# Banded attention with experts: loops over batch pairs written out, and first scores as 64 x 96 products in two output groups

## The chip, the cores and the metric

The kernel runs on one core of a Trainium2 chip. The metric is device time in microseconds (us), taken as the median of several runs. The core has five engines that run side by side and meet at semaphores: TensorE (PE, its weight loads shown as PEld), VectorE (DVE), ScalarE (ACT), GpSimd (POOL) and SyncE (SP), which issues most DMA transfers here.

## What is computed

Input x holds 32 sequences of 256 tokens of width 128. After a layer norm, the result is x plus a windowed attention (16 heads of width 8, each token sees itself and the 31 before it) plus a top-1 mixture of 16 experts and a shared expert. Cut to what matters:

```python
xn = _layernorm(x, axis=-1)
x = x + attention(xn) + ffn(xn)
# attention, B=32, T=256, 16 heads of width 8, W=32
scores = jnp.einsum('bhqd,bhkd->bhqk', Q, K) / scale
allowed = (col <= row) & (row - col < W)
scores = jnp.where(allowed[None, None], scores, -jnp.inf)
attn = jax.nn.softmax(scores, axis=-1)
out = jnp.einsum('bhqk,bhkd->bhqd', attn, V)
# ffn: top-1 of 16 experts, plus a shared one
scores = jax.nn.sigmoid(logits) * mask
gate_up = jnp.einsum('eth,ehf->etf', masked_inputs, gate_up_proj)
shared = jax.nn.silu(x @ w_gate.T) * (x @ w_up.T) @ w_down.T
out = shared + expert_out.sum(axis=0)
```

## The kernel before

The program has three stages. A **prologue** (to about 88 us) loads x in 16 chunks, normalises and transposes it, and computes router logits, the first Q and K, and the first scores of batches 0 and 1. The **attention stage** (88 to about 580 us) works on 32 batches of one sequence, n = 0 to 31, in 16 pairs. The **expert stage** (580 us to the end) runs 80 tiles of sorted tokens through their experts.

Softmax needs the maximum of each query's row. The kernel computes the scores twice. The *first scores* (`first_scores`, L777 on TensorE) put queries on the partitions of the output, so that a reduction on VectorE (`take_first`, L1117) gives each query's maximum. The negated maxima are split in three bf16 parts (`split_max`, L1126 to L1129), transposed (`turn_max`, L851), copied (ACT, L614) and written by a DMA (L403) as extra rows of `stack`, the operand that holds Q and K. The *second scores* (L790) then give keys by queries with the maximum already subtracted. ScalarE takes their exponential (L640) from two banks in turn, and `add_values` (L811) multiplies with V.

A batch has 16 items j. At each one TensorE issues two second-score products, which wait for the exponential of item j - 2. After each odd j come `add_values` for the two items before, and, for j = 1, 3, 5, 7, one unit of first scores of batch n + 2. Between them lie the uses of two shared banks at fixed j: `turn` (j = 3, L822, transposes the attention output), `back` (j = 6, L829, which waits for DVE's `normalise`, L1137 and L1139), `sum` (j = 8, L838 and L841), `max` (j = 10, L851); in even batches `v` (L756) and `q`, `k` (L750, after j = 12 and 14); in odd batches `gate` and `up` (L763). DVE's queue follows the same j by hand: in odd batches it begins with `split` (j = 0, L1003 to L1005, six operations on Q and K), then the maximum of unit 0, `take_gate` (L1155) and `take_up` (L1161), the maximum of unit 1, `normalise`, and so on.

A unit of first scores before covers one half of the queries (`side`) and 8 heads: for each head four products of 32 queries by 64 keys, one into each group of 32 output partitions, 32 products in all, filling a bank of 512 columns. There are four units a batch and two banks (`first_bank`). A unit waits on `max_taken`, so that the maximum of the unit two before it has been read:

```python
step.wait(pe, max_taken, UNITS * n + unit - 1, 2 * UNITS)
last = nc.tensor.matmul(first_bank[unit % 2][blk * WINDOW:(blk + 1) * WINDOW, k * BAND:(k + 1) * BAND],
                        stack[n % SLOTS][0:ROWS_Q, h, 0, q0:q0 + WINDOW],
                        stack[n % SLOTS][0:ROWS_Q, h, 1, k0:k0 + BAND], start=True, stop=True)
```

SP's queue, per pair, loads xnT (L386), writes six Q and K parts of a later batch into `stack` (L398, reading the single buffer `parts`), then a row of maxima, six parts of the next batch, the finished rows of x (L412), and a row of maxima. ScalarE may overwrite `parts` with the next Q (L607) only when those transfers have landed.

On every engine but POOL the pairs are run by `over_pairs`: pairs 0, 1, 14 and 15 are written out, and pairs 2 to 13 run as six turns of a hardware loop that holds two pairs. Inside the loop a semaphore is compared with a register, computed ahead of the wait (L139).

```python
for i in (0, 1):
    emit(i, Step())
with eng.Fori(0, 6) as turn:
    for i in (2, 3):
        emit(i, Step(turn * 2))
for i in (14, 15):
    emit(i, Step())
```

Of the kernel before, what the change touches and what calls it, by code (L numbers as in the profile page):

```python
# [70 lines left out]
UNITS = 4  # L71
# [52 lines left out]
SHARED_PER_PAIR = 16  # L124


class Step:


    def __init__(self, ahead=None):  # L130
        self.ahead = ahead

    def value(self, at_ref, per_pair):
        return at_ref if self.ahead is None else at_ref + self.ahead * per_pair

    def wait(self, eng, sem, at_ref, per_pair):

        if self.ahead is not None or at_ref > 0:
            eng.wait_ge(sem, self.value(at_ref, per_pair))  # L139


class Count:


    def __init__(self, eng, sem):
        self.eng, self.sem, self.n, self.extra = eng, sem, 0, None

# [13 lines left out]

    def enter(self, turn, per_turn):
        self.extra, self.start, self.per_turn = turn * per_turn, self.n, per_turn

    def leave(self, turns):
        assert self.n - self.start == self.per_turn, (self.n - self.start, self.per_turn)
        self.n, self.extra = self.start + turns * self.per_turn, None


def build(nc, x, wq, bq, wk, bk, wv, bv, wo, bo, wr, wgu, wdn, wg, wu, wd, cst, mask_q, mask_k, tok, out):  # L170
    ctx = ExitStack()
    with ctx:
# [107 lines left out]
        prepared, waits_passed = sem("prepared"), sem("waits_passed")  # L280
# [34 lines left out]
        def wait_last(eng, sems, uses, step):  # L315
# [6 lines left out]
            for b, at in last.items():  # L322
                step.wait(eng, sems[b], at, SHARED_PER_PAIR // 2)

# [17 lines left out]
        def over_pairs(eng, emit, count=None, per_turn=0):  # L342

            for i in (0, 1):
                emit(i, Step())
            with eng.Fori(0, 6) as turn:
                if count:
                    count.enter(turn, per_turn)
                for i in (2, 3):
                    emit(i, Step(turn * 2))  # L350
            if count:
                count.leave(6)
            for i in (14, 15):
                emit(i, Step())
# [5 lines left out]

        def pass_wait(eng):

            eng.sem_inc(waits_passed, 1)
# [7 lines left out]
        def _(sp):  # L371
# [8 lines left out]
            def load_xnT(i, step):  # L380

                if i >= 2:
                    shared_wait_out(sp, [("up", i - 2, 1)], step)
                    pass_wait(sp)
# [916 lines left out]
```

## Time and profile before

| | us |
|---|---|
| median of 3 runs | 747.2 (745.56 to 748.89) |
| profiled execution, own time | 750.24 |
| its span, first to last instruction | 748.4 |
| PE busy | 624.5 (83%) |
| PEld busy | 410.1 (55%) |
| DVE busy | 395.9 (53%) |
| ACT busy | 388.8 (52%) |
| POOL busy | 311.4 (42%) |

Matmuls overlap, so PE's busy time is not the time that its work needs; start times of neighbouring instructions tell that better. "Idle" is the time that an engine stood still ahead of an instruction, with what ended it. A step of a loop has the same line whatever turn it is in. `issue` as a releaser means that the profile shows nothing that the engine waited for.

### The profile page before, as it was taken

To read this page: it belongs to the slowest core of one execution; us is meant where nothing else is said; L and a number is where in the kernel's file an instruction comes from. 1 tells how busy PE (TensorE), PEld (TensorE's weight loads), DVE (VectorE), ACT (ScalarE), POOL (GpSimd) and SP (SyncE) were. 2 spreads that over 40 slices of the span, in tenths; PEclk is the share of its full clock that TensorE was granted. 3 is DMA by queue.
4 is the path that set the end of the run, shared out by engine and by line. 5 is a ranking of instruction groups with operands and counts; after the bars stand their busy time and mean duration, and the time that the engine had idled before them with its cause. 6 is when DMAs were issued, how large, how long until landed. Compare 5 with 4: busy or idle time off the path is not lost.

```text
span 748.4 us, 24847 instructions
## 1 busy us (share of the span) xinstructions
PE 624.5 (83%) x9044; PEld 410.1 (55%) x9044; DVE 395.9 (53%) x1000; ACT 388.8 (52%) x1042; POOL 311.4 (42%) x351
## 2 busy tenths in 40 slices
PE   3768869889769996995997799699999899999970
PEld 2657526556446655563664566455755566665540
DVE  4671667966436552662645366355641366665540
ACT  3665244556436563663654466366557355555530
POOL 4653000148704241450523123043030388888885
PEclk9855679999889998997999899899999899999995
DMA  9553288255552643545264243433513155555530
GB/s 257 170 127 114 57 185 191 50 108 110 151 108 66 120 119 60 135 107 107 73 128 111 44 101 72 93 67 75 102 41 74 20 72 73 71 67 70 70 38 0
DMA packets 113457, 71.23 MB, mean 95 GB/s; under 512 B 9728, under 2 KB 106624, under 8 KB 113344
## 3 DMA queue, kind: packets, MB, share of 16 engines
q1 hardware_dynamic: 82512, 43.69, 27.9%
q0 software_dynamic: 15696, 15.10, 12.0%
q10 hardware_dynamic: 15136, 10.78, 5.5%
q8 instruction: 89, 1.46, 0.8%
q14 instruction: 24, 0.20, 0.1%
HBM read 21.26 MB, written 23.36 MB: 60 GB/s over the span
## 4 chain that ended last, share of the span: by engine, by line
PE 48%; issue 9%; DMA 9%; DVE 5%; POOL 3%; ACT 2%; SPq 2%; POOLq 0%; ACTq 0%; DVEq 0%
PE bank L811 8%; PE bank L790 8%; PE bank L763 7%; PE bank L959 6%; DMA stack<-parts 4%; DMA out<-stack 4%; PE bank L841 3%; PE bank L777 3%; PE bank L948 3%; POOL out L550 3%; SPq L398 2%; PE bank L838 2%; PE bank L756 2%; PE bank L941 1%; DVE neg_max L1117 1%
## 5 line engine op out<-in xcount | busy, mean ns | idle before, releaser
L640 ACT ACTIVATE probs<-bank 128x320 f32<-128x320 f32 (+1 forms) x512 | 194.6, 411 | 180.2 <-PE bank L790 175.1
L790 PE MATMUL bank<-stack 123*128 123x160 bf16 (+1 forms) x1024 | 137.0, 234 | 49.8 <-issue 32.4
L520 POOL TENSOR_TENSOR x_res<-x_res,bo_sb 128x512 f32<-128x512 f32 x16 | 21.3, 1329 | 327.4 <-DVE x_res L1148 327.4
L790 PEld LDWEIGHTS bank<-stack 123*128 123x128 bf16 x1024 | 78.5, 100 | 144.0 <-issue 80.5
L1117 DVE TENSOR_REDUCE neg_max<-bank 128x8 f32<-128x512 f32 x128 | 87.6, 688 | 109.8 <-PE bank L777 106.6
L550 POOL DMA_INDIRECT out<-stack x80 | 124.5, 1556 | 27.1 <-issue 17.1
L811 PE MATMUL bank<-probs,v_sb 128*18 128x160 f32 (+1 forms) x2048 | 116.9, 300 | 3.6 <-issue 3.5
L959 PE MATMUL bank<-gu_sb,stack 128*128 x160 | 82.8, 600 | 0.2 <-ACT stack L696 0.2
L512 POOL DMA_INDIRECT sorted_keep<-send,slot x64 | 67.1, 1049 | 27.5 <-issue 14.6
L777 PE MATMUL bank<-stack 120*32 120x64 bf16 x4096 | 62.6, 201 | 1.9 <-issue 1.1
L777 PEld LDWEIGHTS bank<-stack 120*32 120x32 bf16 x4096 | 59.5, 101 | 6.7 <-issue 1.6
L704 ACT ACTIVATE stack<-bank 128x256 f32<-128x256 f32 x80 | 30.7, 384 | 48.0 <-PE bank L959 48.0
L811 PEld LDWEIGHTS bank<-probs,v_sb 128*18 128x18 f32 x2048 | 35.0, 97 | 35.9 <-issue 7.3
L1227 DVE SCALAR_TENSOR_TENSOR stack<-stack,bank 128x256 f32<-128x256 f32 x80 | 33.4, 418 | 32.4 <-ACT stack L704 32.3
L948 PE MATMUL bank<-dn_sb,stack 128*128 x320 | 50.1, 279 | 0.1
L941 PEld LDWEIGHTS bank<-cst_sb,stack 128*128 128x128 f32 x160 | 18.2, 140 | 53.2 <-DVE stack L1230 52.2
L1003 DVE TENSOR_TENSOR q<-q,parts 128x512 f32<-128x512 f32 x15 | 10.4, 696 | 64.5 <-ACT q L608 64.5
L1155 DVE SCALAR_TENSOR_TENSOR gated<-th,bank 128x512 f32<-128x512 f32 x32 | 21.8, 682 | 40.3 <-ACT th L632 36.5
L948 PEld LDWEIGHTS bank<-dn_sb,stack 128*128 128x128 f32 x320 | 41.8, 190 | 0.6 <-issue 0.3
L841 PE MATMUL bank<-wd_sb,hT 128*128 128x128 f32 x256 | 39.9, 280 | 0.0
L763 PE MATMUL bank<-xnT,wg_sb 128*128 128x512 f32 x64 | 38.1, 680 | 1.4 <-DVE x_res L1148 1.4
L763 PE MATMUL bank<-xnT,wu_sb 128*128 128x512 f32 x64 | 38.1, 678 | 0.0
(131 smaller groups left out, 1005.9 us busy)
## 6 DMA issues: line engine op xcount, KB each, us to landing
stack<-parts SPq DMA_DIRECT2D x180, 128.0 KB
sorted_keep<-blank ACTq DMA_DIRECT2D x10, 528.0 KB, 8.2
stack<-sorted_keep SPq DMA_DIRECT2D x80, 66.0 KB, 2.0
x_res<-in_x SPq DMA_DIRECT2D x16, 256.0 KB, 5.0
xnT_keep<-dn_sb ACTq DMA_DIRECT2D x16, 256.0 KB, 3.3
xnT<-xnT_keep SPq DMA_DIRECT2D x16, 256.0 KB
gu_sb<-in_wgu POOLq DMA_DIRECT2D x16, 256.0 KB
out<-x_res SPq DMA_DIRECT2D x15, 256.0 KB, 6.2
```

The lines of the kernel that those rows point to most:

```text
L512: nc.gpsimd.indirect_dma_start(sorted_dram, bass.IndirectOffsetOnAxis(slot[:, t:t + 1].bitcast(U32), 0), send[:, b, k, :], None, bounds_ch ...
L550: nc.gpsimd.indirect_dma_start(out, bass.IndirectOffsetOnAxis(ring[:, s % RING, D:D + 1].bitcast(U32), 0), e_y[:, s % 8, :], None, bounds_ ...
L640: act.activation(probs[:, j % 4, :, 0:width], second_bank[j % 2][:, :].rearrange("p (u w) -> p u w", u=2)[:, :, 0:width], ACT.Exp).then_in ...
L763: nc.tensor.matmul(shared_bank[b][:, :], w[:, f * P:(f + 1) * P], xnT[i % 2][:, :], start=True, stop=True).then_inc(shared_out[b], 1)
L777: last = nc.tensor.matmul(first_bank[unit % 2][blk * WINDOW:(blk + 1) * WINDOW, k * BAND:(k + 1) * BAND], stack[n % SLOTS][0:ROWS_Q, h, 0, ...
L790: last = nc.tensor.matmul(second_bank[j % 2][:, u * 256:u * 256 + width], stack[n % SLOTS][0:ROWS_K, h, 1, k0:k0 + P], stack[n % SLOTS][0: ...
L811: last = nc.tensor.matmul(att_bank[n % 2][row:row + 2 * (DH + 1), col:col + width], values[:, place * (DH + 1):(place + 2) * (DH + 1)], pr ...
L841: last = nc.tensor.matmul(into, hT[:, i % 2, f, at:at + P], wd_sb[:, f * D:(f + 1) * D], start=False, stop=(f == 1))
L948: last = nc.tensor.matmul(shared_bank[s % 2][:, 0:D], e_hT[:, s % 2, f * P:(f + 1) * P], dn_sb[:, bass.ds(experts[s] * (2 * D) + f * D, D) ...
L959: nc.tensor.matmul(first_bank[s % 2][:, :], rowT[:, s % 2, :], gu_sb[:, bass.ds(experts[s] * (2 * F), 2 * F)], start=True, stop=True).then ...
L1117: nc.vector.tensor_reduce(neg_max[:, n % 2, side, GROUPS * half:GROUPS * (half + 1)], first_bank[unit % 2][:, :].rearrange("p (h w) -> p h ...
L1227: nc.vector.scalar_tensor_tensor(e_gated[:, s % 2, :], e_th[:, s % 2, :], 1.0, first_bank[s % 2][:, 0:F], ALU.add, ALU.mult).then_inc(e_ga ...
```

## The change

`over_pairs` now writes all 16 pairs out, on PE, ACT, DVE and SP: no loop, no registers in waits, no computed addresses. The first scores are cut in another way. A product now covers 64 queries by 96 keys (the 64 of their own and the 32 before them), into one of two groups of 64 output partitions. A unit covers `side` and 4 heads, 8 products, 384 columns of a bank; there are eight units a batch, and two of them, into the two banks, stand where one stood. DVE takes two maxima of 384 columns where it took one of 512.

```diff
@@ -33,7 +33,8 @@
 P = 128
 BATCHES, SEQ, D = 32, 256, 128
 HEADS, DH, WINDOW = 16, 8, 32
-BAND = 2 * WINDOW
+HALF = 2 * WINDOW
+BAND = HALF + WINDOW
 EXPERTS, F = 16, 256
 GROUPS = HEADS // 2
 SLOTS = 4
...
@@ -68,7 +69,8 @@
 QUADS = ITEMS // 2
 
 
-UNITS = 4
+UNITS = 8
+UNIT_HEADS = HEADS * 2 // UNITS
 MAX_LEAD = 2
 
 
...
 SHARED = shared_bank_order()
-SHARED_PER_PAIR = 16
 
 
 class Step:
 
 
-    def __init__(self, ahead=None):
-        self.ahead = ahead
-
-    def value(self, at_ref, per_pair):
-        return at_ref if self.ahead is None else at_ref + self.ahead * per_pair
-
-    def wait(self, eng, sem, at_ref, per_pair):
-
-        if self.ahead is not None or at_ref > 0:
-            eng.wait_ge(sem, self.value(at_ref, per_pair))
+    def wait(self, eng, sem, at):
+
+        if at > 0:
+            eng.wait_ge(sem, at)
...
 
     def __init__(self, eng, sem):
-        self.eng, self.sem, self.n, self.extra = eng, sem, 0, None
+        self.eng, self.sem, self.n = eng, sem, 0
 
     def link(self, ins):
 
         ins.then_inc(self.sem, 1)
         self.n += 1
-        self.eng.wait_ge(self.sem, self.n if self.extra is None else self.extra + self.n)
+        self.eng.wait_ge(self.sem, self.n)
...
-        def over_pairs(eng, emit, count=None, per_turn=0):
-
-            for i in (0, 1):
-                emit(i, Step())
-            with eng.Fori(0, 6) as turn:
-                if count:
-                    count.enter(turn, per_turn)
-                for i in (2, 3):
-                    emit(i, Step(turn * 2))
-            if count:
-                count.leave(6)
-            for i in (14, 15):
-                emit(i, Step())
+        def over_pairs(emit):
+
+            for i in range(PAIRS):
+                emit(i, plain)
 
         def over_sorted(emit):
 
...
                                  start=True, stop=True).then_inc(shared_out[b], 1)
 
             def first_scores(n, unit, step):
-                side, half = divmod(unit, 2)
+                side, part = divmod(unit, UNITS // 2)
                 if unit == 0:
-                    step.wait(pe, stack_loaded[n % SLOTS], 96 * (n // SLOTS + 1), 48)
-
-                step.wait(pe, max_taken, UNITS * n + unit - 1, 2 * UNITS)
-                for k in range(GROUPS):
-                    h = GROUPS * half + k
-                    for blk in range(P // WINDOW):
-                        q0 = side * P + blk * WINDOW
+                    step.wait(pe, stack_loaded[n % SLOTS], 96 * (n // SLOTS + 1))
+
+                step.wait(pe, max_taken, UNITS * n + unit - 1)
+                for k in range(UNIT_HEADS):
+                    h = UNIT_HEADS * part + k
+                    for half in range(2):
+                        q0 = side * P + half * HALF
                         k0 = max(0, q0 - WINDOW)
-                        last = nc.tensor.matmul(first_bank[unit % 2][blk * WINDOW:(blk + 1) * WINDOW, k * BAND:(k + 1) * BAND],
-                                                stack[n % SLOTS][0:ROWS_Q, h, 0, q0:q0 + WINDOW],
+                        last = nc.tensor.matmul(first_bank[unit % 2][half * HALF:(half + 1) * HALF, k * BAND:(k + 1) * BAND],
+                                                stack[n % SLOTS][0:ROWS_Q, h, 0, q0:q0 + HALF],
                                                 stack[n % SLOTS][0:ROWS_Q, h, 1, k0:k0 + BAND], start=True, stop=True)
...
@@ -902,8 +867,9 @@
                             add_values(n, j // 2 - 1, step)
                         elif n >= 1:
                             add_values(n - 1, QUADS - 1, step)
-                        if j // 2 < UNITS and n + MAX_LEAD < BATCHES:
-                            first_scores(n + MAX_LEAD, j // 2, step)
+                        if j < UNITS and n + MAX_LEAD < BATCHES:
+                            for unit in (j - 1, j):
+                                first_scores(n + MAX_LEAD, unit, step)
                     for use in shared_uses_after(n, j):
                         shared_use(*use, step)
 
...
@@ -1109,18 +1074,18 @@
 
             def take_first(n, unit, step):
 
-                side, half = divmod(unit, 2)
-                step.wait(dve, first_out, UNITS * n + unit + 1, 2 * UNITS)
+                side, part = divmod(unit, UNITS // 2)
+                step.wait(dve, first_out, UNITS * n + unit + 1)
                 if unit == 0:
 
-                    step.wait(dve, max_split, n - 1, 2)
-                nc.vector.tensor_reduce(neg_max[:, n % 2, side, GROUPS * half:GROUPS * (half + 1)],
-                                        first_bank[unit % 2][:, :].rearrange("p (h w) -> p h w", w=BAND),
+                    step.wait(dve, max_split, n - 1)
+                nc.vector.tensor_reduce(neg_max[:, n % 2, side, UNIT_HEADS * part:UNIT_HEADS * (part + 1)],
+                                        first_bank[unit % 2][:, 0:UNIT_HEADS * BAND].rearrange("p (h w) -> p h w", w=BAND),
                                         AX.X, ALU.max, negate=True).then_inc(max_taken, 1)
...
@@ -1162,9 +1127,10 @@
 
             def batch(n, i, step):
                 for j in range(ITEMS):
-                    if j % 2 == 1 and j // 2 < UNITS and n + MAX_LEAD < BATCHES:
-                        take_first(n + MAX_LEAD, j // 2, step)
-                        if j // 2 == UNITS - 1:
+                    if j % 2 == 1 and j < UNITS and n + MAX_LEAD < BATCHES:
+                        for unit in (j - 1, j):
+                            take_first(n + MAX_LEAD, unit, step)
+                        if j == UNITS - 1:
                             split_max(n + MAX_LEAD, step)
                     if n >= 1 and j == 4:
                         normalise(n - 1, step)
```

On PE, the end of the loop's body before (the last items of an odd batch, then the branch; L790 are second scores, L811 `add_values`, L777 first scores, and what follows the branch in this list is written-out pair 14).

```order
L139 REGISTER_ALU
L790 MATMUL bank<-stack 128x128 x2
L811 MATMUL bank<-probs,v_sb 18x160 x4
L346 REGISTER_ALU
L346 COMPARE_AND_BRANCH
L790 MATMUL bank<-stack 128x160 x4
L811 MATMUL bank<-probs,v_sb 18x128 x4
L777 MATMUL bank<-stack 32x64 x32
```

And now, at the end of an odd batch (L757 are second scores, L778 `add_values`, L744 first scores).

```order
L757 MATMUL bank<-stack 128x128 x4
L778 MATMUL bank<-probs,v_sb 18x160 x4
L757 MATMUL bank<-stack 128x160 x4
L778 MATMUL bank<-probs,v_sb 18x128 x4
L744 MATMUL bank<-stack 64x96 x16
```

The branch is gone between two batches, and 16 products stand where 32 stood.

On PE again, with the waits, one place of first scores between `add_values` and second scores: before

```order
L811 MATMUL bank<-probs,v_sb 18x128 x3
L777 MATMUL bank<-stack 32x64 [waits max_taken]
L777 MATMUL bank<-stack 32x64 x31
```

and now

```order
L778 MATMUL bank<-probs,v_sb 18x160 x3
L744 MATMUL bank<-stack 64x96 [waits max_taken]
L744 MATMUL bank<-stack 64x96 x7
L744 MATMUL bank<-stack 64x96 [waits max_taken]
L744 MATMUL bank<-stack 64x96 x7
```

The place has two waits for DVE. The first is for the reduction of the unit two before, which stood four items earlier and now stands two items earlier.

On DVE, the start of an odd batch, from the end of `split` to `normalise`: before

```order
L1005 TENSOR_TENSOR parts<-k,parts 128x512
L139 REGISTER_ALU
L1117 TENSOR_REDUCE neg_max<-bank 128x8
L139 REGISTER_ALU
L1155 SCALAR_TENSOR_TENSOR gated<-th,bank 128x512
L1161 SCALAR_TENSOR_TENSOR hT<-gated,bank 128x512
L139 REGISTER_ALU
L1117 TENSOR_REDUCE neg_max<-bank 128x8
L1137 RECIPROCAL recip<-bank 128x32
L1139 TENSOR_TENSOR att_n<-bank,recip 128x256
```

and now

```order
L970 TENSOR_TENSOR parts<-k,parts 128x512
L1082 TENSOR_REDUCE neg_max<-bank 128x4 x2
L1120 SCALAR_TENSOR_TENSOR gated<-th,bank 128x512
L1126 SCALAR_TENSOR_TENSOR hT<-gated,bank 128x512
L1082 TENSOR_REDUCE neg_max<-bank 128x4 x2
L1102 RECIPROCAL recip<-bank 128x32
L1104 TENSOR_TENSOR att_n<-bank,recip 128x256
L1082 TENSOR_REDUCE neg_max<-bank 128x4 x4
```

Two reductions stand at each place of one, ahead of the gate, of `take_up` and of `normalise`.

## Rows read from the trace of the kernel before

**Rows 1.** The page's part 2: granted TensorE clock in tenths of full speed, 40 slices of 18.7 us.
```profile
PEclk9855679999889998997999899899999899999995
```

**Rows 2.** The page's part 5: first scores and their maxima, busy us, mean ns, idle.
```profile
L1117 DVE TENSOR_REDUCE neg_max<-bank 128x8 f32<-128x512 f32 x128 | 87.6, 688 | 109.8 <-PE bank L777 106.6
...
L777 PE MATMUL bank<-stack 120*32 120x64 bf16 x4096 | 62.6, 201 | 1.9 <-issue 1.1
```

**Rows 3.** Waits over the whole span: us in total, times, longest us.
```profile
PE bank L790 <- issue: 32.4, 5, 7.8
...
ACT parts L607 <- DMA stack<-parts: 15.0, 6, 5.7
```

**Rows 4.** Timeline of PE at 217 us: start us, us, line, operation, count, idle before.
```profile
216.62 0.47 PE L811 MATMUL bank<-probs,v_sb 128*18 128x160 f32 x8
223.09 0.69 PE L790 MATMUL bank<-stack 123*128 123x160 bf16 x4 [6.00 <-issue]
```

**Rows 5.** Timeline of SP's queue, one load of xnT for each pair.
```profile
216.73 0.35 SPq L386 DMA_DIRECT2D xnT<-xnT_keep  x1
...
251.20 0.36 SPq L386 DMA_DIRECT2D xnT<-xnT_keep  x1
...
280.00 0.35 SPq L386 DMA_DIRECT2D xnT<-xnT_keep  x1
...
315.27 0.36 SPq L386 DMA_DIRECT2D xnT<-xnT_keep  x1
...
342.64 0.35 SPq L386 DMA_DIRECT2D xnT<-xnT_keep  x1
...
379.83 0.36 SPq L386 DMA_DIRECT2D xnT<-xnT_keep  x1
...
408.72 0.35 SPq L386 DMA_DIRECT2D xnT<-xnT_keep  x1
...
444.85 0.36 SPq L386 DMA_DIRECT2D xnT<-xnT_keep  x1
...
472.47 0.35 SPq L386 DMA_DIRECT2D xnT<-xnT_keep  x1
...
507.25 0.36 SPq L386 DMA_DIRECT2D xnT<-xnT_keep  x1
```

**Rows 6.** Timeline of PE around one unit of first scores at 210 us.
```profile
209.63 0.28 PE L790 MATMUL bank<-stack 123*128 123x128 bf16 x2
209.83 0.47 PE L811 MATMUL bank<-probs,v_sb 128*18 128x160 f32 x8
210.12 0.46 PE L777 MATMUL bank<-stack 120*32 120x64 bf16 x32
210.50 0.31 PE L790 MATMUL bank<-stack 123*128 123x160 bf16 x2
```

**Rows 7.** Timeline of PEld in the prologue: eight loads of 128 fp32 columns.
```profile
29.05 0.97 PEld L738 LDWEIGHTS bank<-wr_sb,dn_sb 128*128 128x128 f32 x8
```

**Rows 8.** Maxima: four in a row (timeline), and one longer reduction (groups by line).
```profile
65.12 2.71 DVE L1117 TENSOR_REDUCE neg_max<-bank 128x8 f32<-128x512 f32 x4 [9.22 <-PE bank L777]
...
L1045 DVE TENSOR_REDUCE gu_sb<-gu_sb 128x64 f32<-128x1024 f32 x1 | 1.2, 1212 | 0.0
```

**Rows 9.** Timeline of DVE early in an odd batch (it began at 365.81 us).
```profile
368.89 0.68 DVE L1117 TENSOR_REDUCE neg_max<-bank 128x8 f32<-128x512 f32 x1
369.49 0.67 DVE L1155 SCALAR_TENSOR_TENSOR gated<-th,bank 128x512 f32<-128x512 f32 x1
```

**Rows 10.** Timeline of PE in the same batch.
```profile
369.32 0.46 PE L777 MATMUL bank<-stack 120*32 120x64 bf16 x32
370.29 0.65 PE L822 MATMUL bank<-cst_sb,att 128*128 128x128 f32 x4 [0.51 <-DVE gated L1155]
...
371.38 0.46 PE L777 MATMUL bank<-stack 120*32 120x64 bf16 x32
...
372.35 0.41 PE L829 MATMUL bank<-cst_sb,att_n 128*128 128x128 f32 x2 [0.30 <-DVE att_n L1139]
```

More of the change, by code:

```diff
@@ L390, in stack_parts @@
                 i, half = n // 2, (n % 2) * SEQ
-                step.wait(sp, parts_made, 2 * i + 2, 2)
-                pass_wait(sp)
+                step.wait(sp, parts_made, 2 * i + 2)
                 if n >= SLOTS:
-                    step.wait(sp, second_out, ITEMS * (n - SLOTS + 1), 2 * ITEMS)
-                    pass_wait(sp)
+                    step.wait(sp, second_out, ITEMS * (n - SLOTS + 1))
                 for row, q_part, k_part in zip(PART_ROWS, Q_PARTS, K_PARTS):
-                    both = parts_of(n // 2 if step.ahead is None else 1)[:, q_part:3 + k_part + 1:3 + k_part - q_part, half:half + SEQ]
+                    both = parts_of(n // 2)[:, q_part:3 + k_part + 1:3 + k_part - q_part, half:half + SEQ]
                     sp.dma_start(stack[n % SLOTS][row, :, :, :].rearrange("p h c n -> p (h c n)"), both).then_inc(stack_loaded[n % SLOTS], 16)
@@ L440, in pair @@
                     stack_max(2 * i + 3, step)
-            over_pairs(sp, pair)
+            over_pairs(pair)
             sp.wait_ge(second_out, ITEMS * (BATCHES - 1))
@@ L685, in pair @@
                 batch(2 * i + 1, i, step)
-            over_pairs(act, pair)
+            over_pairs(pair)
             take_att(BATCHES - 1, plain)
@@ L742, in project_first @@
             def project_first(what, i):
-                b = shared_open(pe, (what, i, 0), Step())
+                b = shared_open(pe, (what, i, 0), plain)
                 nc.tensor.matmul(shared_bank[b][:, :], (wq_sb if what == "q" else wk_sb)[:, :], chunkT[i][:, :],
@@ L818, in turn @@
                 b = shared_open(pe, ("turn", n, 0), step)
-                step.wait(pe, att_taken, n + 1, 2)
+                step.wait(pe, att_taken, n + 1)
                 for qt in range(2):
@@ L912, in pair @@
                 batch(2 * i + 1, i, step)
-            over_pairs(pe, pair)
+            over_pairs(pair)
             add_values(BATCHES - 1, QUADS - 1, plain)
@@ L994, in take_stats @@
                 last.then_inc(moments_done, 1)
-            plain = Step()
             def split(i, step):
-                parts = parts_of(i if step.ahead is None else 1)
+                parts = parts_of(i)
                 for k, full in enumerate((q32, k32)):
@@ L1217, in pair @@
                 batch(2 * i + 1, i, step)
-            over_pairs(dve, pair, own, 2 * (2 * 3 + 4))
+            over_pairs(pair)
             normalise(BATCHES - 1, plain)
```

67 lines of the change are left out of this document (25 added, 42 removed).

## The prediction

> **What bounds the kernel now.** I read five views. The span by slices shows the clock: TensorE is granted 0.9 to 1.0 of full speed in the attention stage, with single slices at 0.7 to 0.8 [rows 1]. The waits name one thing that is no work: five times, 32.4 us together, TensorE stood before a second-score product with nothing that the profile shows to wait for [rows 3]. The timeline places the first at 217.09 us, between `add_values` and the first product of a batch [rows 4]. That is where the loop's body ends, and a loop of six turns goes back five times. The timeline of SP's queue gives what such a place costs in all, because SP loads xnT once a pair. The nine intervals in [rows 5] alternate: with a branch in them 34.47, 35.27, 37.19, 36.13 and 34.78 us (mean 35.57), without one 28.80, 27.37, 28.89 and 27.62 us (mean 28.17).
>
> Between branches TensorE sets the pace in the first half of each batch, and VectorE follows closely. In [rows 10] two of TensorE's steps end waits for VectorE: the transposes of `turn` wait 0.51 us for the gate, those of `back` 0.30 us for `att_n`. So I cost the new first scores on both queues.
>
> **The loop written out.** Five intervals fall from 35.57 to 28.17 us: 5 x 7.40 = **37.0 us less**. This holds the standstill (32.4 us) and the slow start behind it, when products run at the lower clock: the first four after the pause took 0.69 us [rows 4], the first two of another batch 0.31 us [rows 6]. It also holds what becomes late next. The plain pairs are those in which SP's transfers of `parts` land hardly in time, and their waits are in the 28.17. The registers that are computed ahead of waits go too; they run on the sequencer beside the array, and I take nothing for them (at most 2 us, 24 batches by the 0.09 us that a batch inside the loop starts later; no gain is the other end).
>
> **First scores on TensorE.** In [rows 6] one unit holds TensorE from 210.12 to 210.50 us, 0.38 us. At 2.4 GHz its 32 products of 64 columns in four groups side by side stream 32 x 64 / 4 / 2.4 = 0.213 us, which leaves 0.17 us for the turnover at its end. The new place has 16 products of 96 columns in two groups: 16 x 96 / 2 / 2.4 = 0.320 us. There are fewer products but more columns a group, since half as many groups run together. One more turnover may come: from the second scores (128 wide) to `add_values` (groups of 32) is 209.63 to 209.83 us, 0.20 us, for 2 x 128 / 2.4 = 0.107 us of stream, so 0.09 us is lost; from `add_values` to the first scores, both in groups of 32, 0.29 us pass for 8 x 160 x 2 / 4 / 2.4 = 0.267 us of fp32 stream, so almost nothing. Afterwards the groups differ there as well (32 against 64). I take 0.32 + 0.17 + 0.09 = 0.58 us against 0.38 us, +0.20 us. 4,096 products [rows 2] are 128 units, 8 of them in the prologue, so 120 places: **+24 us**. Without the extra turnover it is +0.107 x 120 = 13 us, the lower bound.
>
> TensorEngine Tiling (Array Packing) of the Trainium skill, section Key Properties, says that a change of tiling mode drains the engine while a change of tile does not. By that rule the 0.09 us is paid and the place is +0.20 us; were groups of 64 and 32 one mode, +0.11 us.
>
> The stationary operand now has 64 columns. Eight loads of 128 fp32 columns took 0.97 us with the last one's own length in it, about 0.11 us apart [rows 7], which is 0.87 ns a column, or 56 ns for 64 columns; a product streams 96 / 2.4 = 40 ns in its group. If bf16 loads at that pace, the load sets the time: 8 x 56 = 0.45 us instead of 0.32 us, +0.33 us a place, +39 us in all. If bf16 takes half of fp32, as its products do, 28 ns is hidden. I take the second. The old 32-column loads can't decide it: 28 ns against 27 ns of stream.
>
> TensorE: Matmul & The Clock Gate of the Trainium skill, section LDWEIGHTS, gives the time of a load as its columns divided by 1.2 per ns, whatever the rows. That would be 53 ns for 64 columns, and it speaks against this change; the sum would be that of the 56 ns case.
>
> **The maxima on VectorE.** Four in a row took 2.71 us, 0.68 us each; 1,024 elements take 1.212 us against 0.688 us for 512, which is 1.02 ns an element [rows 2, 8]. A maximum of 384 is then 0.68 - 0.13 = 0.55 us, and a place needs 1.10 us instead of 0.68 us, +0.42 us, +50 us of work for VectorE over 120 places. Its total is 53% busy, so the question is where it comes late. In an odd batch `split` holds VectorE until 368.89 us [rows 9], and behind it are queued the maxima, the gate, `take_up` and `normalise`. Replayed with the new numbers: maxima until 369.99 us. The place on TensorE that began at 369.32 us now begins at 369.52 us; its second unit could start at 369.78 us and waits until 370.1 us. The gate follows at 369.99 us and ends at 370.66 us, so `turn` starts at 370.8 us against 370.29 us [rows 10]. `take_up` ends at 371.38 us, the next two maxima at 371.93 and 372.48 us. The place of 371.38 us begins at 371.9 us and its second unit waits from 372.15 to 372.6 us; TensorE is now 1.1 us late. `normalise` ends at 373.3 us and `back` starts 1.05 us after its old 372.35 us. With the last place that is 1.3 us a batch, 0.5 us more than 4 x 0.20. Even batches have no `split`, and in the same replay each maximum is ready within 0.1 us: 0.8 us, no stall. The 15 odd batches add 15 x 0.5 = **+7.5 us**.
>
> **What is given back.** ScalarE waited six times for the transfers of `parts`, 15.0 us, before Q could overwrite them [rows 3]. The transfers start with the pair, so a longer even batch meets a shorter wait: up to 0.8 us in each of six pairs, 4.8 us, and about 1 us for the pairs that the loop's pause spared. I take **-6 us**; nothing at all is the other end.
>
> **Prologue.** There eight maxima follow one another twice, 8 x 0.55 = 4.4 us against 2.71 us, and TensorE waits for them: 2 x 1.65 = **+3.3 us**.
>
> **The sum:** -37.0 + 24 + 7.5 - 6 + 3.3 = -8.2 us. The profiled execution took 750.24 us, so 742.0 us on its own time; that is 3.04 us above the median of the runs, and 747.2 - 8.2 gives **739 us**.
>
> **Rivals.** *Light.* No extra turnover, and VectorE keeps up: -37.0 + 13 - 6 + 3.3 is -27 us, 720 us; with the stalls of the replay -19 us, 728 us. For it: four groups stream without a gap from `add_values` on. Against it: the replay has little room, since TensorE already waits for VectorE twice in [rows 10]. *Heavy loads.* The 56 ns case: 39 instead of 24 us, with the stalls down to 3 us as TensorE is slower itself, +2 us, 749 us.
>
> *Code fetch, slower than before.* The pause at the branch can be read as code that takes 6 us to arrive (the trace names no cause). Written out, every stretch of code is new. If TensorE stood still for 1.3 us in each of 16 pairs, 21 us would come on top: 760 us. It ends above the old time from 12 us, 0.75 us a pair. Against it: pairs 0, 1, 14 and 15 are written out already, and all five pauses on `issue` above 5 us belong to the branch [rows 3]. Runtime: NRT & Kernel Launch of the Trainium skill, section Instruction fetch mechanics, also speaks against it: fetching runs ahead in sequence, and a taken branch breaks it. *No overlap.* If two groups of 64 don't run side by side, a place streams 16 x 40 ns = 0.64 us: 0.54 us more a place than before, 65 us in all, +25 us on the sum: 772 us. Against it: the four groups of 32 do overlap, 32 products in less than 0.46 us [rows 6].
>
> **How the numbers follow.** Chances: the forecast 0.45, light 0.22, heavy loads 0.14, code fetch 0.12, no overlap 0.07. Half a per cent, 3.7 us, is about what a measurement of this kernel can tell from no change. The forecast's own spread is some 8 us to both sides; 0.37 of its 0.45 is beyond 3.7 us of gain, and with light and a little of heavy loads faster has 0.60. Slower takes code fetch, no overlap and 0.03 of heavy loads, 0.22, and 0.18 is left between. The range 721 to 759 us leaves out half of light at its low end, no overlap, and the worst of code fetch.
>
> **What would show it.** Right: no idle of 5 us or more on TensorE between 150 and 550 us, and intervals of SP's xnT loads near 30 us all through. Places of first scores 0.58 us apart from what follows; 0.49 us would be light, 0.7 us heavy loads, 0.9 us no overlap. New waits of first scores for `neg_max` of 0.3 to 0.5 us in odd batches and hardly any in even ones. ScalarE's wait before L607 smaller. The forecast is wrong if pauses on `issue` of over 1 us recur outside the prologue, or if VectorE's queue makes TensorE wait in even batches too.

## The result and the profile after

The changed kernel took **723.4 us** (median of 4 runs, 722.16 to 725.3) against 747.0 us (745.56 to 748.89, 4 runs) for the kernel before: ratio 0.9685, 95% interval 0.9653 to 0.9717. The forecast was 739 us. Its sign held and 723.4 us is inside its range, but 23.6 us were won where it said 8.2 us: sizes were wrong, and the runs below find out which.

The page of the changed kernel (profiled execution 722.73 us):

```profile
span 720.9 us, 19357 instructions
...
PE 640.1 (89%) x6996; PEld 401.2 (56%) x6996; DVE 435.4 (60%) x1128; ACT 387.2 (54%) x1042; POOL 312.5 (43%) x351
...
PEclk9655598999999999999999999999999999999995
...
L1082 DVE TENSOR_REDUCE neg_max<-bank 128x4 f32<-128x384 f32 x256 | 130.4, 551 | 55.1 <-PE bank L744 54.2
```

TensorE is busy for 15.6 us more, and the whole is shorter: the time came out of standstill. The granted clock hardly dips in the attention stage any more [rows 1]: there it was 0.98 on average against 0.94. The maxima hold VectorE for 42.8 us more [rows 2].

The waits of the changed kernel (total us, times, longest):

```profile
PEld bank L744 <- DVE neg_max L1082: 25.0, 88, 1.4
...
ACT parts L575 <- DMA stack<-parts: 9.3, 3, 4.4
...
PE bank L744 <- DVE neg_max L1082: 3.8, 9, 1.1
```

No row of PE on `issue` like that of [rows 3] is left. ScalarE's wait for the transfers of `parts` fell from 15.0 to 9.3 us. The large wait of PEld hurts little: it is the load of the next unit's first weights that waits, and the array behind it is mostly still at work. In batches that nothing else disturbs, only the third place of an odd one is stretched by it (below, 0.81 us instead of 0.53 us). These 0.28 us are the wait for `neg_max` that the forecast wanted to see at 0.3 to 0.5 us, in odd batches and hardly in even ones.

A place of first scores in an even batch (timeline of PE: start, length), to be laid beside [rows 6]:

```profile
288.07 0.47 PE L778 MATMUL bank<-probs,v_sb 128*18 128x160 f32 x8
288.47 0.53 PE L744 MATMUL bank<-stack 120*64 120x96 bf16 x16
288.93 0.31 PE L757 MATMUL bank<-stack 123*128 123x160 bf16 x2
```

From the start of `add_values` to what follows the first scores it is 0.86 us, and was 0.67 us (209.83 to 210.50): **+0.19 us**. `add_values` to first scores takes 0.40 us where [rows 6] have 0.29 us, so 0.11 us is the extra turnover; the place itself, from its first product to what follows, takes 0.46 us for 0.38 us. The forecast had set 0.58 us for this distance and 0.49 us for *light*; that sign misleads, as the extra turnover lies ahead of the first product and not in this distance. With it the place takes 0.57 us. The sixteen loads:

```profile
288.46 0.40 PEld L744 LDWEIGHTS bank<-stack 120*64 120x64 bf16 x16 [0.26 <-issue]
```

The heavy case had eight loads in each of the two groups at 56 ns, 0.45 us. In the trace the products start in pairs, one in each group, and from the third pair on these are 42 to 43 ns apart (at 288.576, 288.619, 288.661, 288.704, 288.747 and 288.789 us), as are the loads between them. That is the 40 ns of a product's stream and little more, so the loads set nothing. (The rule of TensorE: Matmul & The Clock Gate of the Trainium skill, section LDWEIGHTS, columns divided by 1.2, gives a load of 64 columns 53 ns. The trace disagrees: the loads of one group follow each other faster.)

An odd batch of the changed kernel, which began at 410.11 us, PE and then DVE:

```profile
413.93 0.53 PE L744 MATMUL bank<-stack 120*64 120x96 bf16 x16
414.39 0.66 PE L789 MATMUL bank<-cst_sb,att 128*128 128x128 f32 x4
...
415.60 0.81 PE L744 MATMUL bank<-stack 120*64 120x96 bf16 x16
416.34 0.28 PE L757 MATMUL bank<-stack 123*128 123x128 bf16 x2
416.86 0.41 PE L796 MATMUL bank<-cst_sb,att_n 128*128 128x128 f32 x2 [0.24 <-DVE att_n L1104]
```

```profile
412.73 1.01 DVE L1082 TENSOR_REDUCE neg_max<-bank 128x4 f32<-128x384 f32 x2
413.66 0.68 DVE L1120 SCALAR_TENSOR_TENSOR gated<-th,bank 128x512 f32<-128x512 f32 x1
...
414.98 1.01 DVE L1082 TENSOR_REDUCE neg_max<-bank 128x4 f32<-128x384 f32 x2
415.91 0.35 DVE L1102 RECIPROCAL recip<-bank 128x32 f32<-128x32 f32 x1
```

A place takes 0.93 us of VectorE before the gate can start (412.73 to 413.66), where it took 0.60 us [rows 9]: +0.33 us, where the forecast added 0.42 us. `back` starts 6.75 us into the batch and waits only 0.24 us for `att_n`. That is less than the 0.30 us of [rows 10], although VectorE has more to do: TensorE itself came later.

### The profile page after: what moved, and what is told of

Same layout as the page of the kernel before. It is cut to its first block, busy times and chain, and to the rows that moved or that the text cites. A ratio compares the mean times of both kernels' runs of the same rounds, so it can differ in the third digit from the quotient of the medians.

```text
span 720.9 us, 19357 instructions
## 1 busy us (share of the span) xinstructions
PE 640.1 (89%) x6996; PEld 401.2 (56%) x6996; DVE 435.4 (60%) x1128; ACT 387.2 (54%) x1042; POOL 312.5 (43%) x351
## 4 chain that ended last, share of the span: by engine, by line
PE 55%; DMA 6%; DVE 5%; issue 4%; POOL 3%; ACT 2%; SPq 1%; POOLq 0%; DVEq 0%; ACTq 0%
PE bank L778 10%; PE bank L757 9%; PE bank L730 8%; PE bank L925 6%; PE bank L744 5%; DMA out<-stack 4%; PE bank L808 3%; PE bank L914 3%; POOL out L518 3%; DVE neg_max L1082 2%; DMA stack<-parts 2%; PE bank L805 2%; PE bank L723 2%; PE bank L789 2%; PE bank L907 2%
## 5 line engine op out<-in xcount | busy, mean ns | idle before, releaser
L1082 DVE TENSOR_REDUCE neg_max<-bank 128x4 f32<-128x384 f32 x256 | 130.4, 551 | 55.1 <-PE bank L744 54.2
L757 PE MATMUL bank<-stack 123*128 123x160 bf16 (+1 forms) x1024 | 133.5, 229 | 10.1 <-ACT probs L608 8.1
L757 PEld LDWEIGHTS bank<-stack 123*128 123x128 bf16 x1024 | 75.9, 98 | 103.3 <-issue 55.8
L778 PE MATMUL bank<-probs,v_sb 128*18 128x160 f32 (+1 forms) x2048 | 114.2, 295 | 0.1
L744 PE MATMUL bank<-stack 120*64 120x96 bf16 x2048 | 76.4, 215 | 5.7 <-DVE neg_max L1082 3.8
L744 PEld LDWEIGHTS bank<-stack 120*64 120x64 bf16 x2048 | 54.7, 113 | 40.0 <-DVE neg_max L1082 25.0
L778 PEld LDWEIGHTS bank<-probs,v_sb 128*18 128x18 f32 x2048 | 34.6, 96 | 30.7 <-issue 0.7
L907 PEld LDWEIGHTS bank<-cst_sb,stack 128*128 128x128 f32 x160 | 18.7, 140 | 52.9 <-DVE stack L1196 50.8
L968 DVE TENSOR_TENSOR q<-q,parts 128x512 f32<-128x512 f32 x15 | 10.5, 698 | 57.7 <-ACT q L576 57.7
```

The costliest lines, as they stand in the source:

```text
L744: last = nc.tensor.matmul(first_bank[unit % 2][half * HALF:(half + 1) * HALF, k * BAND:(k + 1) * BAND], stack[n % SLOTS][0:ROWS_Q, h, 0, q ...
L757: last = nc.tensor.matmul(second_bank[j % 2][:, u * 256:u * 256 + width], stack[n % SLOTS][0:ROWS_K, h, 1, k0:k0 + P], stack[n % SLOTS][0: ...
L778: last = nc.tensor.matmul(att_bank[n % 2][row:row + 2 * (DH + 1), col:col + width], values[:, place * (DH + 1):(place + 2) * (DH + 1)], pr ...
L1082: nc.vector.tensor_reduce(neg_max[:, n % 2, side, UNIT_HEADS * part:UNIT_HEADS * (part + 1)], first_bank[unit % 2][:, 0:UNIT_HEADS * BAND] ...
```

## The experiments

Below, a batch is timed from its first second-score product to that of the next, in the profiled execution; "quiet" batches are those in which nothing waits for the transfers of `parts` (even ones) and in which GpSimd no longer loads experts (odd ones, 21 to 25; the lowest, or lowest and highest). They repeat within some 0.02 us in most runs.

| kernel | median us | ratio, 95% interval | quiet even | quiet odd |
|---|---|---|---|---|
| changed | 723.4 | 0.9685 (0.9653 to 0.9717) | 13.26 | 14.71 |
| e1 written out, old scores | 705.4 | 0.9437 (0.9382 to 0.9493) | 12.50 | 13.86 |
| e2 loop, new scores | 766.7 | 1.0266 (1.0209 to 1.0322) | 13.56 | 14.64 |
| e3 three turns, old | 725.9 | 0.9734 (0.9679 to 0.979) | | |
| e14 two turns, old | 716.4 | 0.9568 (0.9521 to 0.9616) | 12.80 | 13.92 |
| e5 eight units of 32x64 | 705.2 | 0.9428 (0.9376 to 0.948) | 12.50 | 13.99 |
| e6 e1, four parts | 693.3 | 0.9254 (0.9208 to 0.93) | 12.50 | 13.86 to 14.17 |
| e7 changed, four parts | 712.5 | 0.9513 (0.947 to 0.9555) | 13.26 | 14.71 |
| e8 e1 + a 64-wide product | 724.2 | 0.9678 (0.963 to 0.9726) | 13.45 | 14.47 to 14.67 |
| e9 e1 + a 32-wide product | 708.4 | 0.9442 (0.9393 to 0.949) | 12.58 | 14.21 |
| e10 changed + small copy | 725.4 | 0.9717 (0.9634 to 0.98) | 13.26 | 14.83 |
| e11 changed + longer maxima | 729.7 | 0.9764 (0.9701 to 0.9828) | 13.27 | 15.37 |
| e12 e1 + longer maxima | 714.0 | 0.9542 (0.9482 to 0.9602) | 12.62 | 14.51 |

### Each half of the change alone: e1 and e2

e1 is the changed kernel with the old first scores, units and maxima. e2 is the kernel before with the new ones, its loop kept:

```diff
         def over_pairs(eng, emit, count=None, per_turn=0):
             for i in (0, 1):
                 emit(i, Step())
             with eng.Fori(0, 6) as turn:
...
-UNITS = 4
+UNITS = 8
```

> All pairs written out as in the changed kernel, first scores as before (32 queries by 64 keys, four units a batch). Theory A (the cost of the new first scores is smaller than I forecast, since a longer batch uses up a wait for the transfers of parts): a pair costs about 0.8 us less than in the changed kernel over 15 pairs and the prologue 3.4 us less, so 723 - 15 = 708 us, and ScalarE waits for the parts in most pairs. Theory B (the first scores cost what I forecast, 28.8 us in all, and writing out gave more than 37 us): 723 - 29 = 694 us, with no waits for the parts.

> The loop of the kernel before is kept, first scores as in the changed kernel (64 by 96, eight units). Theory A: in a pair behind a branch the full cost shows, 4 x 0.17 us in each batch and some stall, in the other pairs part of it is used up by the wait for the parts: about 747 + 12 to 18 + 3.4 of prologue, 762 to 768 us. Theory B: 747 + 29 = 776 us. If the two edits simply add up, this is 723 plus what writing out gave (747 less e1).

Measured: e1 705.4 us, 42.5 us below the 747.9 us of before in those runs; e2 766.7 us, 18.8 us above. The two add up to -23.7 us, and both together gave -23.6 us. So neither half visibly helps or hinders the other, and **both terms were mis-sized**: writing out brings 42.5 us, not 37.0 us, and the new scores cost 18.8 us, not 28.8 us (24 + 7.5 - 6 + 3.3). The kernel that beats both is e1, and it computes everything.

### What the loop costs: e3 and e14

```diff
-            with eng.Fori(0, 6) as turn:
+            with eng.Fori(0, 3) as turn:
...
-                for i in (2, 3):
-                    emit(i, Step(turn * 2))
+                for i in (2, 3, 4, 5):
+                    emit(i, Step(turn * 4))
```

> The kernel before with three turns of four pairs instead of six turns of two: two branches back instead of five, waits still against registers. If all of the gain sits at the branch (6.5 us of standstill and about 2 us of slow start each), it is 3 x 8.5 = 25 us less, a little of it given back as waits for the parts: 722 to 725 us. If the registers in waits cost something of their own, this gains only 3 x 7.4 = 22 us or less, and e1 gains much more than 5/3 of it.

e14 has two turns of six pairs in the same way.

> The kernel before with its loop holding six pairs in two turns, so that it goes back once instead of five times (three turns went back twice and took 725.9 us; written out, 705.4 us); old first scores. It asks what the loop costs beside its branches: registers in the waits, computed addresses. Theory A, a branch back costs the 7.3 us that three of them gave (22.0 / 3) and the registers some 2 to 6 us in all: 725.9 - 7.3 is 718.6 us, and 13.2 us remain to 705.4 us, of which 7.3 us are the branch and 6 us the rest. Rival B, branches alone, those that are left dearer than those that went (10.3 us each, as 20.5 / 2): 715.6 us or less. In the trace: one pause of TensorE on `issue` above 5 us, and undisturbed batches inside the loop against 12.50 and 13.86 us written out; by A they are longer by 0.1 us or more.

Measured 725.9 and 716.4 us. With 5, 2, 1 and 0 branches back the times are 747.9, 725.9, 716.4 and 705.4 us: 7.3 us for each of the first three, then 9.6 and 11.0 us. The interval of each kernel's time is some 4 us to both sides, so these prices are not clearly told apart. Here are the longer of e3's two pauses and the only one of e14, both timelines of PE:

```profile
279.74 0.56 PE L790 MATMUL bank<-stack 123*128 123x160 bf16 x3 [7.54 <-issue]
```

```profile
339.32 0.69 PE L790 MATMUL bank<-stack 123*128 123x160 bf16 x4 [9.86 <-issue]
```

The kernel before paused for 6.5 us on average (32.4 / 5), e2 with the same two-pair body for 5.7 to 8.4 us, e3 for 7.5 and 6.2 us, e14 for 9.9 us. Only e14's pause lies outside what a body of two pairs shows, and it is a single one; that pauses grow with the body is not shown.

What TensorE waits for at a branch, its own rows don't say. The transfers on the DMA queue that brings in instructions (`q8 instruction` on the pages) give a hint. There are thirteen such pauses, five each in the kernel before and in e2, two in e3 and one in e14. In every one, a transfer of 16 KB starts 0.12 to 0.27 us after TensorE has stopped; the next starts 3.5 to 7.0 us after the stop and lands before the restart. In the first pause before, 217.09 to 223.09 us, they start at 217.24 and 220.56 us. So the pauses look like code being brought in behind a branch. No run changes the fetching alone, so this is argued and not shown.

Beside the branches, the loop costs something in every turn: quiet even batches take 12.80 us in e14 for 12.50 us written out, and 13.56 us in e2 for 13.26 us, 0.30 us each; quiet odd ones differ by 0.07 us or less. Twelve even batches in the loop make at most 3.6 us. 716.4 us lies between A's 718.6 us and B's 715.6 us, and the traces show a part of each: one dearer pause, and some cost inside the loop. What in the loop it is, registers in waits or computed addresses, was not tried.

### Units and waits, or products: e5

e5 is e1 with eight units, two at a place, each with its own wait and maximum, but the products are still 32 queries by 64 keys and a unit fills 256 columns.

```diff
-UNITS = 4
+UNITS = 8
...
-                                        first_bank[unit % 2][:, :].rearrange("p (h w) -> p h w", w=BAND),
+                                        first_bank[unit % 2][:, 0:UNIT_HEADS * BAND].rearrange("p (h w) -> p h w", w=BAND),
```

> All pairs written out, products of 32 queries by 64 keys as before, but in eight units of 4 heads (256 columns), two at each place, as in the changed kernel. It has the two waits and the two maxima of the change without its products. If the products (1.5 times the stream in each group and one more turnover) are what costs, this is within 3 us of e1. If the shorter distance between a unit and the maximum that it waits for costs, it lies near the changed kernel, 10 us or more above e1.

705.2 us, as e1, with the same 12.50 us in even batches. Quiet odd ones are 0.13 us longer (13.99 for 13.86 us), 2 us over fifteen, which the medians don't show. So twice as many units, waits and reductions cost little as long as VectorE reads no more columns. What costs is the wider product and the longer maximum.

### Is it given back where ScalarE waits for `parts`? e6 and e7

Four of the six transfers of `parts` are made, and the two smallest part products are left out of the scores, which makes them less exact; e6 is e1 with this edit, e7 the changed kernel. (The counts in the waits for these transfers change with it.)

```diff
-                for row, q_part, k_part in zip(PART_ROWS, Q_PARTS, K_PARTS):
+                for row, q_part, k_part in zip(PART_ROWS[0:4], Q_PARTS, K_PARTS):
```

> e1 (all pairs written out, first scores of 32 by 64) with four instead of six transfers of parts per batch into stack: the two smallest of the six part products are left out of every score, so the result is less exact. ScalarE's waits for these transfers (22.4 us in 9 waits in e1, some 0.6 us of each there anyway) go. Theory A (the wait for the parts hides part of what the new first scores cost): 705 - 15 = 690 us here and 723 - 6 = 717 us in e7, so the new first scores then cost about 27 us instead of 18. Theory B (the cost really is 18 us, and no wait takes part in it): e6 and e7 lie 18 us apart, wherever both are.

> The changed kernel with the same four transfers (the same two part products left out). Theory A: 717 us, 27 us above e6, even batches at 13.26 us as now against 12.5 us in e6. Theory B: 18 us above e6.

693.3 and 712.5 us: 19.2 us apart, where e1 and the changed kernel are 18.0 us apart. A said 27 us and fell; 18 us was B's. But B's reason, that no such wait takes part, doesn't hold either. The waits in e1, in e6 and in e7 (the changed kernel's stand above: 9.3 us, 3 times):

```profile
ACT parts L573 <- DMA stack<-parts: 22.4, 9, 8.4
```

```profile
ACT parts L573 <- DMA stack<-parts: 7.6, 2, 4.5
```

```profile
ACT parts L575 <- DMA stack<-parts: 3.4, 2, 2.3
```

From e1 to the changed kernel they fall by 13.1 us. And the edit did not remove them: those of batches 0 and 6 stay, 7.6 us in e6 and 3.4 us in e7, so in the first eight batches the pair still holds what it was to take out. Behind them it does its work. In batches 8 to 26 the ten even ones are 7.6 us longer with the new scores when these waits are gone (e7 less e6) and 2.5 us when they are not: 5.1 us come back through the waits. For the ten odd ones, 9 to 27, it is 3.9 and 7.5 us. One thing in e6 had no counterpart in e7, in each of the six odd batches 9 to 19 (timeline of PE in e6):

```profile
227.30 0.63 PE L742 MATMUL bank<-stack 120*32 120x64 bf16 x23
228.27 0.29 PE L742 MATMUL bank<-stack 120*32 120x64 bf16 x9 [0.34 <-issue]
```

TensorE pauses for 0.33 to 0.37 us in the middle of a unit and waits for nothing that the profile shows. Such pauses occur in every written-out kernel with the old scores (e1, e5, e6, e8, e9, e12) and inside a unit in none with the new ones (the changed kernel, e7, e10, e11), which issue 2,048 products fewer. In four of e6's six a transfer on the instruction queue was under way and in two none, so that queue does not explain them. The cause is not shown.

### The turnover: e8 and e9

```diff
                 step.wait(pe, max_taken, UNITS * n + unit - 1)
+                nc.tensor.matmul(first_bank[unit % 2][0:64, 0:96], stack[n % SLOTS][0:ROWS_Q, 0, 0, 0:64],
+                                 stack[n % SLOTS][0:ROWS_Q, 0, 1, 0:96], start=True, stop=True)
                 for k in range(GROUPS):
```

> e1 with one additional product of 64 queries by 96 keys ahead of the 32 products of each unit, into a corner of the bank that they overwrite. It puts a change from groups of 32 to groups of 64 and one back into each of 120 places. If a change of group width costs 0.09 to 0.11 us, a place grows by 2 x 0.1 + 0.04 = 0.24 us, 29 us in all less up to 8 us of shorter waits for the parts: 705 + 21 to 29 = 726 to 734 us. If changing between 64 and 32 costs nothing, it grows by 0.04 us: about 709 us.

e9 has `0:32` for `0:64`, twice.

> The control for e8: the additional product has 32 queries by 96 keys, in a group of 32. No change of width; 0.01 to 0.04 us a place, so 705 to 709 us by either theory.

The 32-wide product costs 0.08 us in a quiet even batch, 0.02 us a place; the 64-wide one 0.95 us, 0.24 us a place. (Quiet odd ones of e9 take 14.21 us for the 13.86 us of e1. But e1 and e6 have some of 14.15 to 14.18 us too, without any extra product, so this is not the product's price.) e8's rows, timeline of PE in an even batch:

```profile
398.86 0.47 PE L778 MATMUL bank<-probs,v_sb 128*18 128x160 f32 x8
399.26 0.23 PE L737 MATMUL bank<-stack 120*64 120x96 bf16 x1
399.42 0.42 PE L744 MATMUL bank<-stack 120*32 120x64 bf16 x32
```

0.40 us to the 64-wide product, as in the changed kernel; 0.16 us on to the next, of which a lone product's stream is 96 / 2.4 = 40 ns. So each change of group width costs 0.11 to 0.12 us, and the same product in a group of the neighbours' width next to nothing. (Key Properties in TensorEngine Tiling (Array Packing) of the Trainium skill has a change of tiling mode drain the engine. The pair agrees, and gives it a size here.) The total, 724.2 us, stayed below the 726 us of A: its quiet odd batches grew by 0.6 to 0.8 us, not 0.96 us.

### VectorE's part: e10, e11 and e12

Behind the maxima of each place VectorE gets work that nobody uses: a copy of one column (e10), or a reduction of 256 columns, 408 ns (e11 on the changed kernel, e12 on e1).

```diff
+                        nc.vector.tensor_copy(spare[:, 4 * n + j // 2:4 * n + j // 2 + 1], bo_sb[:, 0:1])
```

```diff
+                        nc.vector.tensor_reduce(spare[:, 4 * n + j // 2:4 * n + j // 2 + 1], cst_sb[:, 0:256], AX.X, ALU.max)
```

> The changed kernel with one small VectorE copy (128x1, about 0.1 to 0.16 us) behind the two maxima of each of the 120 places; the copy is work that nobody uses. It asks whether VectorE's queue has any slack left where the new first scores stand. Theory A: in odd batches TensorE goes at VectorE's pace up to the gate and `normalise` (places 1 and 2 of 4), so an odd batch gets 0.2 to 0.5 us longer and an even one stays at 13.26 us: 726 to 731 us. Rival B, VectorE has slack everywhere: 723.4 us within 1.5 us, no batch longer by over 0.1 us. Rival C, VectorE sets the pace in every batch: even batches longer by 0.4 us and more too, over 733 us.

> The changed kernel with one more VectorE reduction (128x256 from a constant tile, about 0.42 us, its result unused) behind the two maxima of each of the 120 places: the same amount of work that the change itself added to VectorE, once more. Theory A, TensorE waits for VectorE at the gate and `normalise` of odd batches: 0.42 us at the first, 0.84 us at the second, with the places behind up to 1.3 us in an odd batch, almost nothing in an even one: 15 x 0.84 to 1.3 is 13 to 20 us more than the changed kernel, 736 to 743 us. Rival B, slack: within 3 us of 723.4 us.

> The kernel with every pair written out and the old first scores (705.4 us) with the same extra VectorE reduction (128x256, about 0.42 us, result unused) behind each maximum, so that a place has about the VectorE work of the changed kernel but TensorE's products are the old ones. It measures the VectorE part of the change by itself. Theory A, what the prediction's replay held: VectorE's extra work is paid in odd batches, 0.8 to 1.3 us each, and hardly in even ones, so 705.4 + 12 to 20 is 717 to 725 us. Then the 0.2 us a place on TensorE must be mostly hidden behind it in odd batches, since both together cost 18 us. Rival B: VectorE's work is absorbed (TensorE's products alone make the 18 us): 705.4 to 709 us.

Measured: e12 714.0 us, 8.6 us above e1; e11 729.7 us, 6.2 us above the changed kernel; e10 725.4 us, 2.0 us above, which its interval does not tell from nothing. All three land below what A gave and above B, and the batches show that A's mechanism holds at a smaller size. Even batches hardly notice (12.62 for 12.50 us, 13.27 for 13.26 us). Quiet odd ones grow by 0.65 us in e12 and by 0.66 us in e11, as much as two reductions, 0.33 us each from start to start. They are the two ahead of `normalise`; those of the third and fourth place cost nothing there. e12 in batch 21, which began at 405.08 us, PE and then DVE:

```profile
409.36 0.66 PE L788 MATMUL bank<-cst_sb,att 128*128 128x128 f32 x4 [0.31 <-DVE gated L1118]
...
411.83 0.41 PE L795 MATMUL bank<-cst_sb,att_n 128*128 128x128 f32 x2 [0.70 <-DVE att_n L1102]
```

```profile
410.55 0.41 DVE L1130 TENSOR_REDUCE spare<-cst_sb 128x1 f32<-128x256 f32 x1
410.87 0.35 DVE L1100 RECIPROCAL recip<-bank 128x32 f32<-128x32 f32 x1
```

`back` starts 6.75 us into the batch, to 0.01 us where it starts in the changed kernel, and in e1 it starts at 6.09 us (404.45 - 398.36). So **VectorE alone puts `back` where it is**, and TensorE's longer first three places lie under the wait (0.70 us in e12, 0.24 us in the changed kernel). Only the fourth place, behind `back`, comes on top: 0.66 + 0.19 = 0.85 us, which is 14.71 - 13.86 us.

## Why the prediction was right in sign and wrong in size

Two steps carry most of the miss. The prediction laid TensorE's and VectorE's lateness on top of each other in odd batches, where only the later one counts, and priced the longer maxima too high; and it took what the loop costs, and what the waits for `parts` can give back, from a kernel that still had the loop. Term by term:

**What bounded the kernel: held.** The five pauses on `issue` were the loop's, and went with it.

**The loop, -37.0 us: mis-sized, measured -42.5 us.** The step that failed is the yardstick (the interval of e1, some 4 us to both sides, just leaves 37.0 us out). The plain pairs of [rows 5] (28.17 us) lie inside the loop too, so whatever the loop costs in every turn was in both sides of the difference. Against e1, the forecast's "nothing" for the registers stands at up to 3.6 us (0.30 us in each of twelve even batches), above its bound of 2 us; e3 gave 7.3 us a branch, as forecast (7.40 us). The remaining 1.9 us is not divided. The two traces offer one candidate: between 90 and 580 us, apart from the branches, TensorE's pauses on `issue` of 0.15 us and more come to 4.6 us before and to 2.2 us in e1.

**First scores on TensorE, +0.20 us a place: held**, 0.19 us in the trace, and its parts too: extra turnover 0.11 us (forecast 0.09 us; e8 gives 0.12 us), loads hidden, two groups side by side. What failed is the next step, that all 120 places pay it: in odd batches three of four don't.

**VectorE's stall: mechanism right, size wrong.** It came in odd batches, ahead of `back` (0.24 us) and in those from 9 to 19 ahead of `turn` too (0.23 us), and not in even ones. But an odd batch grew by 0.85 us, not 1.3 us. Two errors in the replay: it added 0.42 us a place to VectorE's chain where start to start it is 0.33 us (in the row 368.89 to 369.49 of [rows 9] the old maximum already showed 0.60 us and not 0.68 us), and it put TensorE's lateness on top of VectorE's where the two run side by side and the later one counts. Fifteen odd batches: 15 x 0.45 = 6.75 us too much. Even batches: 0.76 us for 0.80 us, 0.6 us.

**Given back, -6 us: mechanism right, too small.** By batches the new scores should cost 15 x (0.76 + 0.85) + 3.4 = 27.6 us, and cost 18.0 us: 9.6 us came back. The forecast counted the six waits for `parts` of the kernel with the loop, 15.0 us. With the loop written out there are nine, 22.4 us (e1), and these are what the longer batches meet; 9.3 us are left. In the profiled executions of e1 and the changed kernel, 17.3 us apart, batches 0 to 7 are 1.0 us longer where 6.4 us were due (the waits in batches 0 and 6 fall from 13.6 to 8.4 us), and the even ones from 8 to 26 2.5 us where 7.6 us were due. That is 10.5 us; the other stretches nearly cancel.

e6 and e7 come out 19.2 us apart for partly other reasons. Their profiled executions differ by 16.9 us, 10.7 us less than 27.6 us. Of these, 2.8 us lie in the first eight batches, where waits for `parts` were left. 3.7 us lie in the odd ones from 9 to 19, 1.4 us longer instead of 5.1 us: `split` is slower there in both (last section), and e6's six pauses, 2.1 us together, have no counterpart in e7. 1.9 us lie behind the start of batch 31, where the two kernels do the same work. That the two pairs agree within 1.2 us is in part chance.

**Prologue, +3.3 us: held**, 3.4 us from the first place of first scores to the first batch (27.12 for 23.68 us; e1 has 22.80 us, and against it this is 4.3 us). The changed kernel's attention stage began another 2.4 us late in its profiled execution, ahead of all changed work; e7, e10 and e11 show 0.3 to 1.3 us of that.

Together: 5.5 us from the loop, and from the scores 6.75 + 0.6 + 3.6 - 0.1 = 10.8 us; 16.3 us, against the 15.4 us between -8.2 and -23.6 us. The 0.9 us between them are two medians of the kernel before, 747.9 us beside e1 and 747.0 us here.

**The rivals.** *Light*, 720 to 728 us, comes nearest to the time but for reasons that did not hold: the turnover is there (e8), and VectorE does not keep up in odd batches (e12). *Heavy loads*: refuted, products of one group follow each other at 42 to 43 ns and not at 56 ns. *No overlap*: refuted, the place takes 0.46 us and not 0.64 us of stream alone. (Its price was 0.02 us a place too high: 0.64 + 0.17 + 0.09 - 0.38 is 0.52 us, 62 us in all.) *Code fetch*: no pause on `issue` above 0.24 us between 90 and 560 us in the changed kernel. With the old scores written out, small ones do occur, 2.2 us in all in e1, 3.3 us in e6 and up to 5.2 us (e9): that rival's mechanism cannot be ruled out for all of them, but at a quarter of its price or less. (Instruction fetch mechanics in Runtime: NRT & Kernel Launch of the Trainium skill has fetching run ahead in sequence. The absence of long pauses agrees.)

## What to carry to other kernels

Measure what a loop costs against code outside the loop; pairs inside it carry the same tax and hide it. A wait that soaks up a longer batch must be taken as it will be in the new kernel: here it was 15.0 us with the loop and 22.4 us without. When two engines both get longer on the way to the same join, find which one the join waits for and count that one up to there, and the other only behind it: adding both, with maxima priced 0.09 us a place too high, was the largest error here, 6.75 us. And when two edits come together, price each alone: here one earned 42.5 us and the other cost 18 us, and the half that earned was the better kernel, 705.4 us.

## What was not expected

- Every long pause at a branch holds two 16 KB transfers on the instruction queue, the first 0.12 to 0.27 us after TensorE stops.
- VectorE's splits ran slower beside GpSimd's scaling of `send`, and GpSimd beside them: the cast took 0.56 and 0.43 us, GpSimd's four operations 3.17 and 1.73 us (changed kernel, DVE and then POOL; first together, then apart). It reaches TensorE: `turn` starts 4.75 us into such a batch and 4.28 us into a quiet one, and the batch takes 15.17 us for 14.71 us. (SBUF: two separate sides in SBUF — State Buffer of the Trainium skill lets the two engines contend for one pair of ports. The pair of rows fits; no run took either engine's work away.)

```profile
352.67 0.56 DVE L969 CAST parts<-q 128x512 bf16<-128x512 f32 x1
...
409.87 0.43 DVE L969 CAST parts<-q 128x512 bf16<-128x512 f32 x1
```

```profile
352.34 3.17 POOL L469 TENSOR_SCALAR send<-x_res,send_scale,send_shift 128x128 f32<-128x128 f32 x4
...
406.96 1.73 POOL L469 TENSOR_SCALAR send<-x_res,send_scale,send_shift 128x128 f32<-128x128 f32 x4
```
